# Feed-forward scale groups accumulated in one PSUM bank that is rescaled in place

## The edit

For gate and up, the four scale groups of a block are now summed in one bank: the bank holds the sum so far, is multiplied in place by the ratio of this group's scale to the next one's, and the next group's product accumulates onto it; after the last group it is multiplied by the last scale, in SiLU's own scale for gate and in the gate times up operation for up. Three banks serve in turn. The y banks are treated alike: after each block of the down products VectorE multiplies them by a row of ratios of down scales, broadcast over the partitions by DMA from a small scratch tensor in DRAM that the kernel fills. The weights of the first ten down blocks are then the exact 4-bit values, with two matmuls instead of three; only the last block is dequantised and split as before. Gate and up streams are staggered by steps of one product: stream s has its group g at step 4s + 3g, and the down products follow 21 steps behind, one at every other step. Hand-written rounds shrink from 7 to 2.

```diff
-WRITTEN = 7
+WRITTEN = 2
+LAG = 21
+BANKS = 3
...
+            def spread_ratios(n):
+
+                if n == 0:
+                    sp.wait_ge(sem.ratio_stored, 16)
+                    all_turned(sp, last - 2)
+                if n == 4:
+                    all_turned(sp, last - 1)
+                out = b.ratio[0][:, 2 * n:2 * n + 2, :] if n < 4 else b.ratio[1][:, :, :]
+                sp.dma_start(out, A_ratio[2 * n:2 * n + 2].rearrange("(a g) o -> a g o", a=1).broadcast_to(
+                    [P, 2, DIM])).then_inc(sem.ratio_loaded, 16)
...
-            def down_high(n):
-
-                act.wait_ge(sem.fw_done, n + 1)
+            def down_copy(n):
+
+                out, at = down_tiles(n)
+                act.wait_ge(sem.joined, len(gu_pieces) + n // 2 + 1)
                 if n == 0:
 
                     act.wait_ge(sem.v_done, tiles)
-                    act.wait_ge(sem.t_done, EIGHTS * last)
-                act.activation(down_part(w.dn[0], n), down_scratch(n), ACT.Copy).then_inc(sem.fhi_done, 1)
+                if n == 4:
+
+                    all_turned(act, last - 1)
+                words = b.packed[(len(gu_pieces) + n // 2) % 2][:, 2 * P * (n % 2):2 * P * (n % 2 + 1)]
+                act.activation(out[:, at:at + 2, :], words.bitcast(F8).rearrange("p (g n) -> p g n", n=DIM), ACT.Copy,
+                               scale=64.0).then_inc(sem.dn_copied, 1)
+
+            def last_high():
+
+                act.wait_ge(sem.fw_done, 1)
+                act.activation(w.last[0][:, :], tmp.fw[:, :], ACT.Copy).then_inc(sem.last_high_done, 1)
...
+            def gate_up_ratios():
+
+                dve.wait_ge(sem.gu_scale_loaded, 16)
+                dve.tensor_scalar(c.gu_scale[:, :, :], b.gu_scale[:, :, :], TINY, None, ALU.add).then_inc(
+                    sem.gu_ratio_step, 1)
+                dve.wait_ge(sem.gu_ratio_step, 1)
+                dve.reciprocal(b.gu_inverse[:, :, :], c.gu_scale[:, :, 1:KD]).then_inc(sem.gu_ratio_step, 1)
+                dve.wait_ge(sem.gu_ratio_step, 2)
+                dve.tensor_tensor(c.gu_scale[:, :, 0:KD - 1], c.gu_scale[:, :, 0:KD - 1], b.gu_inverse[:, :, :],
+                                  ALU.mult).then_inc(sem.gu_ratio_done, 1)
+
+            def down_ratios():
+
+                dve.wait_ge(sem.upper_loaded, 16)
+                dve.wait_ge(sem.lower_loaded, 16)
+                dve.tensor_scalar(tmp.ratio[:, :], tmp.lower[:, :], TINY, None, ALU.add).then_inc(sem.dn_ratio_step, 1)
+                dve.wait_ge(sem.dn_ratio_step, 1)
+                dve.reciprocal(tmp.ratio[:, :], tmp.ratio[:, :]).then_inc(sem.dn_ratio_step, 1)
+                dve.wait_ge(sem.dn_ratio_step, 2)
+                dve.scalar_tensor_tensor(out=tmp.ratio[:, :], in0=tmp.upper[:, :], scalar=TINY, in1=tmp.ratio[:, :],
+                                         op0=ALU.add, op1=ALU.mult).then_inc(sem.ratio_made, 1)
+
+            def last_scaled():
+
+                dve.wait_ge(sem.dn_scale_loaded, 16)
+                dve.wait_ge(sem.qr_done, tiles)
+                dve.wait_ge(sem.kr_done, tiles)
+                dve.wait_ge(sem.joined, len(gu_pieces + down_pieces))
                 dve.scalar_tensor_tensor(
-                    out=down_scratch(n),
-                    in0=b.packed[(len(gu_pieces) + n // 2) % 2][:, g * P:(g + pair_size(n)) * P].bitcast(F8).rearrange(
-                        "p (g n) -> p g n", n=DIM),
-                    scalar=64.0, in1=down_part(tmp.dn_scale, n), op0=ALU.mult, op1=ALU.mult).then_inc(sem.fw_done, 1)
+                    out=tmp.fw[:, :], in0=b.packed[(len(pieces) - 1) % 2][:, 2 * P:3 * P].bitcast(F8), scalar=64.0,
+                    in1=tmp.dn_scale[:, :], op0=ALU.mult, op1=ALU.mult).then_inc(sem.fw_done, 1)
...
+        self.step_at = {4 * s + (KD - 1) * g: (s, g) for s in range(2 * KI * self.chunks) for g in range(KD)}
+        self.counts, acts, dves = {}, 0, 0
+        for n, at in enumerate(sorted(self.step_at)):
+            s, g = self.step_at[at]
+            if self.by_act(s % 2, g):
+                acts += 1
+            else:
+                dves += 1
+            self.counts[s, g] = n + 1, acts, dves
+
+    def by_act(self, kind, g):
+
+        return kind == 0 or g < 2
...
+    def steps(self, m, i):
+
+        for x in range(8):
+            s, g = self.step_at.get(8 * (KI * m + i) + x, (None, None))
+            back = 8 * (KI * m + i) + x - LAG
+            down = None
+            if back >= 0 and back % 2 == 0 and back < 8 * KI * self.chunks:
+                down = back // 8 // KI, back // 8 % KI, back % 8 // 2
+            yield x, s, g, down
...
+    def bank(self, s):
+
+        return self.ps.sums[s % BANKS][:, :]
...
+    def act_scale(self, act, m, i, kind, g):
+
+        s = self.stream(m, i, kind)
+        if s == 0 and g == 0:
+            act.wait_ge(self.sem.gu_ratio_done, 1)
+        act.wait_ge(self.sem.product_done, self.counts[s, g][0])
+        act.activation(self.bank(s), self.bank(s), ACT.Copy, scale=self.scale(s, g)).then_inc(self.sem.act_scaled, 1)
...
+    def gate(self, act, m, i):
...
+        act.activation(self.b.gated[i % RING][:, :], self.bank(s), ACT.Silu, scale=self.scale(s, KD - 1)).then_inc(
+            sem.act_scaled, 1)
...
     def act_round(self, act, m, i):
...
+        for x, s, g, down in self.steps(m, i):
+            if s is not None and self.by_act(s % 2, g):
+                if g == KD - 1:
+                    self.gate(act, *self.parts(s)[0:2])
+                    if not cur:
+                        self.root_table(act)
+                else:
+                    self.act_scale(act, *self.parts(s), g)
+            if x == 6 and (cur or i == 0) and (m, i) > (0, 0):
+                self.h_high(act, *self.parts(self.stream(m, i, 0) - 2)[0:2])
...
...
+    def dve_scale(self, dve, m, i, kind, g):
+
+        s = self.stream(m, i, kind)
+        dve.wait_ge(self.sem.product_done, self.counts[s, g][0])
+        dve.tensor_scalar(self.bank(s), self.bank(s), self.scale(s, g), None, ALU.mult).then_inc(
+            self.sem.dve_scaled, 1)
+
+    def gated(self, dve, m, i):
+
+        s = self.stream(m, i, 1)
+        x = self.b.gated[i % RING][:, :]
+        self.taken(dve, s - 1, KD - 1)
+        dve.wait_ge(self.sem.product_done, self.counts[s, KD - 1][0])
+        dve.scalar_tensor_tensor(out=x, in0=self.bank(s), scalar=self.scale(s, KD - 1), in1=x, op0=ALU.mult,
+                                 op1=ALU.mult).then_inc(self.sem.dve_scaled, 1)
+
+    def rescale(self, dve, m, k, j):
 
         sem = self.sem
-        q, bank, part, scale = self.product_parts(i, kind, g)
-        dve.wait_ge(sem.act_scaled, self.products // 2 * m + q // 2 + 1)
-        dve.wait_ge(sem.product_done, self.products * m + q + 1)
-        dve.scalar_tensor_tensor(out=part[:, :], in0=bank[:, :], scalar=scale, in1=part[:, :],
-                                 op0=ALU.mult, op1=ALU.add).then_inc(sem.dve_scaled, 1)
-
-    def gate_times_up(self, dve, m, i):
-
-        sem, b = self.sem, self.b
-        dve.wait_ge(sem.up_added, KI * m + i + 1)
-        dve.wait_ge(sem.silu_done, KI * m + i + 1)
-        x = b.part[0][0][i % RING]
-        dve.tensor_tensor(x[:, :], x[:, :], b.part[1][0][i % RING][:, :], ALU.mult).then_inc(sem.mul_done, 1)
+        if m == 0 and k == 0 and j == 0:
+            dve.wait_ge(sem.ratio_loaded, 16 * (KI // 2))
+        dve.wait_ge(sem.down_done, CHUNK * (KI * m + k) + j + 1)
+        row = self.b.ratio[0][:, k, :] if k < 8 else self.b.ratio[1][:, k - 8, :]
+        dve.tensor_tensor(self.ps.y[j][:, :], self.ps.y[j][:, :], row, ALU.mult).then_inc(sem.rescaled, 1)
...
+        if g > 0:
+            self.taken(pe, s, g - 1)
+        elif s >= BANKS:
+            self.taken(pe, s - BANKS, KD - 1)
+        elif s == 0:
+            pe.wait_ge(sem.rowlo_done, GROUPS * self.tiles)
+        elif s == 1:
+            pe.wait_ge(sem.shift_done, EIGHTS * self.tiles)
         else:
-
-            back = self.last_in_ring(q, len(self.ps.sums), self.products - 1)
-            if back < 0:
-                back -= 1
-            read = sem.dve_scaled if back % 2 else sem.act_scaled
-            wait(pe, read, self.products // 2 * m + back // 2 + 1)
+            pe.wait_ge(sem.v_copied, self.tiles)
...
-        self.nc.tensor.matmul(bank[:, :], w.gu[:, g, column:column + P], zT[1][:, g, :], start=True, stop=False)
-        self.nc.tensor.matmul(bank[:, :], w.gu[:, g, column:column + P], zT[0][:, g, :], start=False,
-                              stop=True).then_inc(sem.product_done, 1)
+        self.nc.tensor.matmul(self.bank(s), w.gu[:, g, column:column + P], zT[1][:, g, :], start=(g == 0), stop=False,
+                              skip_group_check=True)
+        self.nc.tensor.matmul(self.bank(s), w.gu[:, g, column:column + P], zT[0][:, g, :], start=False,
+                              stop=True, skip_group_check=True).then_inc(sem.product_done, 1)
...
+        if k > 0:
```

(228 more changed lines are left out.)

344 lines of the change are left out of this document (101 added, 243 removed).

## The program it belongs to

```python
x = x + cross_attention(layernorm(x), ctx, pos, pos, Wq, Wkv, Wout, bout)     # x: 64 x 128 x 512, 32 heads
x = x + ffn(layernorm(x), gate_up_packed, gate_up_scales, down_packed, down_scales)

def ffn(x, ...):                      # I = 1408, H = 512, groups of 128 inputs
    w = fp4_value(nibble) * scale[input // 128, output]
    gate, up = split(x @ w_gate_up.T)             # 4 scale groups of inputs
    h = silu(gate) * up
    y = h @ w_down.T                              # 11 scale groups of inputs
    return y / sqrt(mean(y * y, axis=-1) + 1e-6)
```

## Where the time went without the edit

| | us |
|---|---|
| median of 3 runs (lowest, highest) | 330.21 (327.56, 330.92) |
| span of the profiled execution, slowest core | 327.0 |
| spans of the 8 cores in it | 321.2 to 327.0 |
| PE busy | 309.9 (95%) |
| PEld busy | 249.8 (76%) |
| DVE busy | 241.4 (74%) |
| ACT busy | 192.9 (59%) |
| POOL busy | 153.8 (47%) |
| share of PE in the chain that ended last | 85% |

### Profiler output for the unedited kernel

The page is one execution under the profiler, slowest core; times in us unless marked ns, Lnnn a source line. Parts: engine busy times, 40 slices in busy tenths (PEclk is TensorE's granted clock), DMA queues, the critical chain, the costliest instruction groups (busy, mean ns, idle before and its releaser), DMA issues.

```text
span 327.0 us, 6207 instructions; the slowest of 8 cores (321.2 to 327.0 us)
## 1 busy us (share of the span) xinstructions
PE 309.9 (95%) x2244; PEld 249.8 (76%) x2244; DVE 241.4 (74%) x400; ACT 192.9 (59%) x313; POOL 153.8 (47%) x148
## 2 busy tenths in 40 slices
PE   0999979999999999999999999999999999999993
PEld 0887758878888887777777788888888878888772
DVE  5646987688787888899997986587775765555564
ACT  5533274556465565544777767556566856565664
POOL 5088471042323221220257667755656865656530
PEclk9999995999999999999999999999999999999998
DMA  6965735345352525564000000000000200000003
GB/s 189 264 207 141 198 107 143 98 127 153 101 155 84 157 67 144 162 204 130 26 5 2 0 0 3 0 0 2 1 2 0 96 33 2 0 0 2 1 0 128
DMA packets 15465, 25.62 MB, mean 78 GB/s; under 512 B 2572, under 2 KB 4556, under 8 KB 15308
## 3 DMA queue, kind: packets, MB, share of 16 engines
q1 hardware_dynamic: 15436, 25.24, 26.1%
HBM read 10.19 MB, written 2.10 MB: 38 GB/s over the span
## 4 chain that ended last, share of the span: by engine, by line
PE 85%; DVE 5%; DMA 3%; SPq 2%; issue 2%; ACT 2%; POOL 1%; ACTq 0%; DVEq 0%
PE turned L1815 9%; PE scores L1797 8%; PE scores L1798 8%; PE misc_b L1086 7%; PE misc_a L1086 6%; PE misc_c L1086 5%; PE turned L1180 5%; PE scores L1158 5%; PE av_ps L1197 4%; PE misc_b L1815 4%; PE av_ps L1815 4%; PE misc_a L1797 4%; PE misc_a L1798 4%; PE misc_b L1097 3%; PE av_ps L1104 3%; PE misc_c L1097 2%
## 5 line engine op out<-in xcount | busy, mean ns | idle before, releaser
L1570 POOL TENSOR_TENSOR part<-part 128x512 f32<-128x512 f32 x43 | 57.8, 1347 | 17.1 <-DVE part L1721 17.1
L1721 DVE SCALAR_TENSOR_TENSOR part<-scores,gu_scale_columns,part 128x512 f32<-128x512 f32 x58 | 43.4, 749 | 26.8 <-ACT part L1638 25.4
L1638 ACT ACTIVATE part<-scores,gu_scale_columns 128x512 f32<-128x512 f32 x58 | 39.9, 688 | 31.2 <-PE scores L1798 31.2
L1797 PE MATMUL scores<-zT,w_gu 128*128 128x512 f32 x116 | 46.2, 398 | 0.5 <-DVE part L1721 0.4
L1798 PE MATMUL scores<-zT,w_gu 128*128 128x512 f32 x116 | 45.3, 390 | 0.0
L826 DVE TENSOR_REDUCE shift<-scores 128x8 f32<-128x1024 f32 x32 | 39.0, 1219 | 6.6 <-PE scores L1158 6.3
L501 ACT ACTIVATE et<-turned 128x1024 f32<-128x1024 f32 x32 | 32.7, 1022 | 17.6 <-PE turned L1180 10.4
L1577 POOL TENSOR_TENSOR h<-part,h 128x512 fp32r<-128x512 f32 x21 | 27.8, 1323 | 30.5 <-ACT h L1661 30.5
L1815 PE MATMUL turned<-w_dn,h 128*128 128x512 f32 x132 | 36.8, 390 | 0.0
L1721 DVE SCALAR_TENSOR_TENSOR part<-misc_a,gu_scale_columns,part 128x512 f32<-128x512 f32 x28 | 21.0, 750 | 13.7 <-ACT part L1638 13.6
L1638 ACT ACTIVATE part<-misc_a,gu_scale_columns 128x512 f32<-128x512 f32 x30 | 20.6, 688 | 16.1 <-PE misc_a L1798 16.1
(11 more groups left out here) (141 smaller groups left out, 626.2 us busy)
## 6 DMA issues: line engine op xcount, KB each, us to landing
kstack<-kT SPq DMA_DIRECT2D x48, 128.0 KB, 2.7
qstack<-qT SPq DMA_DIRECT2D x48, 128.0 KB, 2.8
x_all<-in_x SPq DMA_DIRECT2D x8, 256.0 KB, 4.2
out<-x_all SPq DMA_DIRECT2D x8, 256.0 KB, 2.0
dn_scale<-in_L_ffn_down_scales SPq DMA_DIRECT2D x1, 1408.0 KB, 6.7
packed<-in_L_ffn_gate_up_packed SPq DMA_DIRECT2D x5, 256.0 KB, 3.4
ctx<-in_ctx SPq DMA_DIRECT2D x8, 128.0 KB, 3.0
wkv_raw<-in_L_xattn_Wkv SPq DMA_DIRECT2D x2, 512.0 KB, 7.6
```

What stands on the lines that cost most here:

```text
L1570: engine.tensor_tensor(x[:, :], x[:, :], b.part[kind][1][i % RING][:, :], ALU.add).then_inc(sem.up_added if kind else sem.gate_added, 1)
L1638: act.activation(part[:, :], bank[:, :], ACT.Copy, scale=scale).then_inc(sem.act_scaled, 1)
L1721: dve.scalar_tensor_tensor(out=part[:, :], in0=bank[:, :], scalar=scale, in1=part[:, :], op0=ALU.mult, op1=ALU.add).then_inc(sem.dve_scale ...
L1797: self.nc.tensor.matmul(bank[:, :], w.gu[:, g, column:column + P], zT[1][:, g, :], start=True, stop=False)
```

## A guess before measuring

The prediction took TensorE to bound the kernel where the change acts. Its terms summed as 330.2 - 18.2 + 7.7 + 1 + 2 = 322.7 us; as a stall relieves the next, it forecast 320 us, range 312 to 329.

## Timing with the edit

Change in run time: +2.0%.

The changed kernel took 334.38 us (median of 4 runs, 333.63 to 335.59), the kernel before 330.56 us in the same comparison (327.56 to 331.25): a ratio of 1.0201, 95% interval 1.0117 to 1.0286. It is slower, although TensorE issues 80 matmuls fewer (2164 against 2244 in the two pages). The interval lies wholly above 1, so the direction is clear; the size, 1.2 to 2.9%, is less so. Ratios and intervals leave out the executions in which some cores ran at a lower clock, while medians are over all executions, so a ratio is not the quotient of the two medians beside it.

A forecast was written before the change was run, and what follows sets the result against it.

The forecast's parts named there:

- The removed work: Down products in ten of eleven blocks: 80 matmuls of 0.227 us fewer, 18.2 us, all on TensorE's path.
- the price of the change of stages: Where the last attention tile meets the first gate and up products: feeding three banks in place behind its exponentials, 2 us.
- The strongest way to the other side: Product-rescale-product chain with ScalarE's queue sets the pace, 0.8 us a round; broadcasts delay last tile, 3 us; 333 us; slower: 0.09.
- late rescales: Gate and up rounds: some ScalarE rescales come late and expose a weight load, 0.35 us a round, 7.7 us over 22.
- 1 us at the next norm: VectorE's six operations a round, some 4.4 us, plus two more where the next norm is made, fill it: 1 us.
- ScalarE would be crowded: In each 5.4 us round ScalarE has seven operations, 4.8 us, five crowding together, so that some come late.

## Review

### Why the prediction was wrong

**The removed work was right.** The prediction took 80 down matmuls of 0.227 us, 18.2 us, off the path of a kernel whose TensorE was always busy there. The counts of the two pages differ by 80, and with two pieces of preparatory work moved later (that on the last down block and the ratio tables) the kernel did become faster: 323.6 us against 330.6 before.

**The step that failed was the price of the change of stages.** The prediction gave 2 us for the first products on three banks "behind the exponentials of the last tile". The trace shows 13.9 us lost between the last scores matmul and the first down product, and that turned a gain into a loss. The main cause is one of order, not of the rescaling. The last weight piece could be loaded only when its buffer was free. Before, VectorE freed it early and the load was issued at 159.1 us; after the change ScalarE freed it, by a copy late in its list, and the load was issued at 177.7 us. In VectorE's list the unpacking and the scaling of that piece stood ahead of the residual of tile 6; in the kernel before, half of the unpacking stood there too and waited for nothing, as its load was early. So VectorE sat idle for 8.75 us until the piece landed, TensorE waited 6.0 us for the bank that the residual empties and then ran 2.2 us longer at the lower clock level. With the work on the last block (unpacking, scaling, split and copy) alone moved behind the last tile the kernel took 324.8 us instead of 334.4, ratio to the kernel before 0.9813 (0.9752 to 0.9874), and the loss in this stretch fell by 9.6 us; with nothing but the residual moved ahead of the unpacking and scaling it took 327.2 us. A late load and an early place in the list were both needed for the stall; an earlier release of the buffer, with the order left as it was, was not tried. Some 4.3 us of the stretch are still lost with the work moved, so even without the stall the price was more than the 2 us. The two kernels show the order and the buffer's wait; the prediction costed the new operations by their durations and did not ask what each waits for and who stands behind it.

**The strongest way to the other side was the wrong one.** The case named for a slower kernel was the chain from product to rescale to product at 0.8 us a round, with broadcasts of ratios delaying the last tile, 333 us. The time came out near that by coincidence, for another reason. With both pieces of preparatory work moved, cutting every rescale from 512 columns to one took 323.6 to 320.3 us; in the traces it saved 5.3 us from the first down product to the last matmul, 0.24 us for each of the 22 rounds, and 1.2 us ahead of that. So shortening the chain is worth 6.5 us, two thirds of the 9.6 us that the order cost. That the broadcasts as such delay the tile was not tried alone. TensorE shows no wait that ended with a DMA between 165 and 203 us, and the late load waited for a buffer, not for them; but the row of scales behind it, issued after one more broadcast, cost VectorE a further 0.75 us.

**The rounds were mis-sized, on the safe side.** The prediction put 7.7 us of late rescales and 1 us at the next norm, 8.7 in all, into the 22 rounds. From the first down product to the last matmul the trace lost 6.0 us against the removed work, and 1.1 us of those are one wait for GpSimd's low part of h behind the last product, which the prediction did not count. That ScalarE would be crowded held: from 210 to 230 us it was busy 15.7 us of 20, against 12.4 before. But the waits of TensorE in the rounds are mostly for VectorE: with both pieces moved 3.8 us on core 2, against 1.2 for ScalarE.

**Not foreseen at all** were 2.6 us ahead of the feed-forward. Making the ratio tables later took 334.4 to 333.1 us, a difference that the intervals do not separate from none, and with the last block's work moved too the stretch was as long as before the move (162.8 against 162.6 us, medians of the cores), so the cause of these us is open. The range of 312 to 329 us had no room for a stall of this kind.

### What to carry to other kernels

When a change moves small preparatory work in an engine's list, follow each moved operation to what it waits for (a DMA, and what frees that DMA's buffer) and to what stands behind it: a 0.7 us operation behind a late load cost 7 us here, and all the work on that load 10 us. When another engine takes over the release of a buffer, look where that release stands in its list. Work whose result is needed only rounds later belongs behind the last operation that TensorE waits for, above all where stages overlap and no engine has a reserve. And if removing work from the bound engine makes a kernel slower, look for a dip in the slices of the page before blaming the new pipeline. To price one stage, compare distances between marks that every kernel has: here they agree on the eight cores within 0.2 us in the rounds, while whole spans differ by 6 us.

### What the runs showed of the hardware

Rescaling a PSUM bank in place costs about the same as evicting it. Groups of the kernel after, 160 to 331 us (busy us, mean ns, idle before):

```profile
L1534 ACT ACTIVATE scores<-scores,gu_scale_columns 128x512 f32<-128x512 f32 x75 | 49.2, 663 | 19.1 <-PE scores L1679 19.1
...
L1622 DVE TENSOR_TENSOR turned<-turned,ratio 128x512 f32<-128x512 f32 x40 | 27.6, 693 | 4.9 <-PE turned L1705 4.8
...
L1603 DVE TENSOR_SCALAR scores<-scores,gu_scale_columns 128x512 f32<-128x512 f32 x15 | 11.2, 750 | 6.1 <-PE scores L1679 6.1
```

ScalarE's 663 ns from PSUM to PSUM compares with 688 ns from PSUM to SBUF in the kernel before (its L1638), and TensorE goes on accumulating onto the rescaled values.

A table load that TensorE had not waited for came onto the path, since SiLU now reads the bank itself. In the kernel before it took 1.28 us as well, at 181.3 us, with TensorE busy for the whole window. ScalarE's timeline of the kernel with both pieces of work moved:

```profile
181.73 0.66 ACT L1537 ACTIVATE misc_a<-misc_a,gu_scale_columns 128x512 f32<-128x512 f32 x1
182.41 1.28 ACT L1546 ACT_TABLE_LOAD   x1
183.70 0.69 ACT L1546 ACTIVATE gated<-scores,gu_scale_columns 128x512 f32<-128x512 f32 x1
```

TensorE waited 0.9 us for that bank. The load takes 1.28 us, with 0.02 us free in front and 0.01 us behind. The Trainium skill, "ScalarE: Activation LUTs", in "What ACT_TABLE_LOAD costs", gives 1283 ns for the load and a further 1380 ns for a drain; the trace agrees on the load and shows no drain beside it.
